# Counting eigenvalues by runs of rows: the bisection's Sturm counts rewritten, and row transposes moved into the first layer's last part

## The chip, the cores and the metric

The program runs on one core of one Trainium2 chip. The metric is the device time of one execution in microseconds (us), of which the median of several runs is given. TensorE (PE) multiplies matrices, VectorE (DVE) and ScalarE (ACT) work on 128 partitions element by element, GpSimd (POOL) does small work beside them, and SyncE (SP) issues the DMAs.

## The reference, cut to what matters

The network has four layers on 64 graphs of 128 nodes with 128 features, all with the same 128 x 128 adjacency matrix. Behind every layer stands a residual sum and a layer norm.

```python
x = _layernorm(x + _L0_gnn_ref(x, adj, ...))   # aggregation, two linear maps, two batch norms
x = _layernorm(x + _L1_gnn_ref(x, adj, ...))   # uses the eigenvectors of a matrix made from adj
x = _layernorm(x + _L2_gnn_ref(x, ..., adj, ...))
x = _layernorm(x + _L3_gnn_ref(x, adj, ...))   # ends in four LSTMs
# in _L1_gnn_ref:
L_norm = d_inv_sqrt[:, None] * L * d_inv_sqrt[None, :]
_, U = jnp.linalg.eigh(L_norm)
agg = jnp.einsum('mn,bnd->bmd', U.T, features)
h = jax.nn.relu(agg @ W1 + b1)
out = h @ W2 + b2
return jnp.einsum('nm,bmd->bnd', U, out)
```

The eigenvectors depend on the adjacency matrix alone, the first layer on x and the adjacency matrix. So both can be computed side by side.

## The kernel before, in words

The eigenproblem is solved in steps. A Householder reduction (k from 0 to 125) makes a tridiagonal matrix with the diagonal `diag` and the negated squared off-diagonal `noff2`, both held as 128 numbers in every partition. Partition p then looks for the p-th eigenvalue by itself. This is the bisection: three passes (`PASSES`), each with 15 probes (`PROBES`). A pass counts, for each probe, how many eigenvalues lie below it, as the number of negative pivots of the shifted matrix. The first pass uses 128 x 15 probes over all partitions and takes the rank from a sum over partitions on TensorE; the two others use each partition's own interval.

The pass before runs over the rows from both ends to the middle row `MID` (64): at each of 64 steps a reciprocal of the last pivot and a multiply-add for the one end (L802, L543) and the same for the other (L805, L543), each on 15 elements. All shifted rows are written ahead by one operation on 1920 elements (L795); behind the steps stand the sign test (L813) and the sum over rows (L814). Behind the first pass come L817, L819 and TensorE's sum at L1640.

Then two refinement rounds (`ROUNDS`) compute the eigenvector for the eigenvalue found (from L844 on). In the second one, `chain` puts the row statistics of the first layer's output (`row_stats`, L620) between the dependent steps. `finish_norm(FIRST)` hands the variance of 48 of the 64 graphs to ScalarE for a square root, `input_root(FIRST)` makes the reciprocal (L626), and ScalarE then scales these 48 rows of the second layer's first product (`scaled_rows`, L1372). Behind the round, VectorE works out the sign and length of the vector (up to L1017), which needs another square root of ScalarE (waited for at L1013), and `input_root(REST)` releases the other 16 graphs.

The order on each engine is written out by hand; every wait is a semaphore. While VectorE bisects, TensorE and ScalarE compute the first layer in three parts, by 16 groups of 4 graphs: part a (aggregation L1622, hidden product L1631, their copies and squares on ScalarE), the batch scale on POOL (13 dependent small operations, L439 to L451), part c (rectifier, second product L1649), a second batch scale, and part d (affine copy L1352, residual sum and transpose on TensorE L1660 and L1662, copy into X L1357). After part d, ScalarE takes a logarithm needed by the third layer (L1362), and then all 16 groups of rows are transposed (TensorE L1532, copies L1365). The second layer's first product (L1685) needs all of them, and its copies are the scaled rows. In the gaps of parts a, c and d small products for the back-transformation run (`wy_hop`, `wy_keep`).

Of the kernel before, what the change touches and what calls it, by code (L numbers as in the profile page):

```python
# [28 lines left out]
TPG = 4  # L29
# [31 lines left out]
FAR = 1e30  # L61
SMALL, HUGE = 1e-15, 1e15
# [19 lines left out]
def build(nc, x, adj, adj_t, cols, mats, wih, whh, edges, out):  # L82
    ctx = ExitStack()
    with ctx:
# [105 lines left out]
        attn = OT[:, 10 * E:12 * E].rearrange("p (c e) -> p c e", c=2)  # L190
        qs = [OT[:, 12 * E + h * GW:12 * E + (h + 1) * GW] for h in range(2)]
# [58 lines left out]
        def sc(j):  # L250
            return sm[:, j:j + 1]
# [254 lines left out]
        def _(dve):  # L506
# [275 lines left out]
            did(v.tensor_tensor(VB[:, :], VB[:, :], scr[:, :], ALU.max))  # L782
            link(v.tensor_tensor(sc(STEP), sc(HI), sc(LO), ALU.subtract))
# [6 lines left out]
            pv = pivots.rearrange("p (i w) -> p i w", w=PROBES)  # L790
            probe, cnt, cnt2 = sg[:, 64:64 + PROBES], sg[:, 80:80 + PROBES], sg[:, 48:48 + PROBES]
            for ps in range(PASSES):
                link(v.tensor_scalar(probe, (grid_idx if ps == 0 else probe_idx)[:, :], sc(STEP), sc(LO),
                                     ALU.mult, ALU.add))
                link(v.tensor_tensor(sh, diag[:, :].unsqueeze(2).to_broadcast([N, N, PROBES]),  # L795
                                     probe.unsqueeze(1).to_broadcast([N, N, PROBES]), ALU.subtract))
                dn = did(v.tensor_copy(pv[:, 0, :], sh[:, 0, :]))
                up = did(v.tensor_copy(pv[:, N - 1, :], sh[:, N - 1, :]))
                for i in range(1, MID + 1):
                    b = N - 1 - i  # L800
                    dve.wait_ge(s_vec, dn)
                    r_dn = did(v.reciprocal(cnt, pv[:, i - 1, :]))  # L802
                    dve.wait_ge(s_vec, up)
                    if b >= MID:
                        r_up = did(v.reciprocal(cnt2, pv[:, b + 1, :]))  # L805
                    dve.wait_ge(s_vec, r_dn)
                    dn = did(axpy(pv[:, i, :], cnt, noff2[:, i:i + 1], sh[:, i, :]))
                    dve.wait_ge(s_vec, r_up)
                    if b > MID:
                        up = did(axpy(pv[:, b, :], cnt2, noff2[:, b + 1:b + 2], sh[:, b, :]))  # L810
                need(dn)
                link(axpy(pv[:, MID, :], cnt2, noff2[:, MID + 1:MID + 2], pv[:, MID, :]))
                link(v.tensor_scalar(pivots, pivots, 0.0, None, ALU.is_lt))  # L813
                link(v.tensor_reduce(cnt, pivots.rearrange("p (i w) -> p w i", w=PROBES), AX.X, ALU.add))  # L814
# [13 lines left out]
            link(axpy(sc(LAM), sc(STEP), (PROBES + 1) / 2.0, sc(LO)))  # L828

# [5 lines left out]
            for rnd in range(ROUNDS):  # L835
# [80 lines left out]
                need(ins)  # L916
                did(v.tensor_tensor(inv2[:, 0, :], poly[:, 0, 1:N + 1], size, ALU.mult))
# [20 lines left out]
                if rnd == ROUNDS - 1:  # L938
                    input_root(FIRST)
# [297 lines left out]
        def _(act):  # L1237
# [83 lines left out]
            for s in range(G + 1):  # L1321
# [5 lines left out]
                if s:  # L1327
                    g = s - 1
                    o = OT[:, g * GW:(g + 1) * GW]
# [17 lines left out]
            for s in range(G + 1):  # L1347
                if s < G:
                    g = s
                    if g >= 2:  # L1350
                        act.wait_ge(d0["tr"], g - 1)
                    a.activation(buf[0][g % 2][:, :], OT[:, g * GW:(g + 1) * GW], ACT.Identity, scale=bnp[:, 4:5],  # L1352
                                 bias=bnp[:, 5:6]).then_inc(d0["affine"], 1)
                if s:
# [164 lines left out]
        def _(pe):  # L1519
# [134 lines left out]
            for h in WY_GAP1:  # L1654
                wy_hop(h)
            for g in range(G):
# [7 lines left out]
                ins.then_inc(d0["tr"], 1)  # L1664
                if g in WY_D:
                    wy_hop(WY_D[g])

            pe.wait_ge(c0["squared"], G)
            for g in range(G):
                pe.wait_ge(d0["added"], g + 1)  # L1670
                if g >= 2:
                    pe.wait_ge(f1["turned_copied"], g - 1)
                for k in range(TPG):
                    ins = turn(bank[1 + g % 2][:, k * N:(k + 1) * N], X[:, (g * TPG + k) * D:(g * TPG + k + 1) * D])
                ins.then_inc(f1["turned"], 1)
# [286 lines left out]
```

## Time and profile before

| | us |
|---|---|
| median of 3 runs | 1213.91 |
| lowest and highest run | 1212.46, 1215.34 |
| the profiled execution | 1215.09 |
| its span, first to last instruction | 1213.4 |
| busy in it: PE | 1027.2 |
| DVE | 913.8 |
| ACT | 612.5 |
| POOL | 246.1 |

All durations below are from the profiled execution, so sums are made against its 1215.09. Instructions of one engine can overlap by some hundredths of a microsecond. A time in square brackets behind a row is the idle time of the engine in front of it, with the instruction that ended it. A row can hold several equal instructions that follow each other (x8). A duration of a matmul is modelled.

### The profile page before, as it was taken

The numbers are of one execution on the slowest core, as the hardware profiler recorded it, in microseconds if no ns is written. First come the engines' busy times: TensorE is split into PE (matmuls) and PEld (weight loads), VectorE is DVE, ScalarE is ACT, GpSimd is POOL, SyncE is SP. The second block draws the span as 40 slices with busy tenths as digits, with TensorE's granted clock in tenths as the row PEclk, the third lists the DMA queues.
The fourth block names the chain that finished last, engine by engine and source line by source line (L and its number), as shares of the span: only waits on it lengthen the run. The fifth ranks groups of instructions, "written<-read, shape, count | busy, mean of one in ns | idle before, by whom it ended". The sixth has DMA issues, their size and how long they took to land.

```text
span 1213.4 us, 18341 instructions
## 1 busy us (share of the span) xinstructions
PE 1027.2 (85%) x4559; PEld 768.5 (63%) x4559; DVE 913.8 (75%) x4405; ACT 612.5 (50%) x1931; POOL 246.1 (20%) x796
## 2 busy tenths in 40 slices
PE   4888777777778867872499999999999999999996
PEld 3666666666666532552487988778844445667885
DVE  6999988888888999999778464877644445555776
ACT  2333333333335979670685432114687555555555
POOL 6444444444441010000000000000000000000396
PEclk9999999999999979896699999999999999999998
DMA  5000000000000000000100000000000000000013
GB/s 168 2 2 1 2 1 1 1 1 1 1 2 1 1 1 1 1 1 1 70 1 1 1 1 1 1 1 1 2 0 1 1 0 1 1 1 0 1 47 93
DMA packets 11674, 12.54 MB, mean 10 GB/s; under 512 B 688, under 2 KB 9136, under 8 KB 11312
## 3 DMA queue, kind: packets, MB, share of 16 engines
q1 hardware_dynamic: 11568, 11.37, 3.1%
q8 instruction: 37, 0.61, 0.2%
q14 instruction: 69, 0.57, 0.2%
HBM read 7.17 MB, written 4.19 MB: 9 GB/s over the span
## 4 chain that ended last, share of the span: by engine, by line
PE 50%; DVE 36%; ACT 6%; issue 5%; POOL 1%; DVEq 1%; ACTq 0%; POOLq 0%
PE bank L1898 13%; PE bank L1906 9%; PE bank L1529 6%; DVE whh_sb L543 5%; DVE RT L543 4%; DVE sm L543 3%; DVE sg L802 3%; PE bank L1770 2%; PE bank L1757 2%; ACT OT L1472 2%; DVE sm L733 2%; DVE sg L805 2%; PE bank L1808 2%; PE bank L1796 2%; DVE scr L538 1%
## 5 line engine op out<-in xcount | busy, mean ns | idle before, releaser
L1529 PE MATMUL bank<-RT 128*128 128x128 f32 (+62 forms) x504 | 173.0, 441 | 76.6 <-DVE RT L543 74.1
L1529 PEld LDWEIGHTS bank<-RT 128*128 128x128 f32 x504 | 126.6, 311 | 125.4 <-DVE RT L543 123.2
L1898 PE MATMUL bank<-H,wih_sb 128*128 128x256 f32 (+2 forms) x624 | 203.0, 474 | 2.1 <-ACT OT L1472 2.1
L1472 ACT ACTIVATE OT<-bank,bsum 128x256 f32<-128x256 f32 (+2 forms) x312 | 150.5, 565 | 92.9 <-PE bank L1906 77.6
L1898 PEld LDWEIGHTS bank<-H,wih_sb 128*128 128x128 f32 x624 | 117.3, 190 | 79.2 <-issue 49.0
L1259 ACT ACTIVATE colw<-buf,mt 128x1 f32<-128x1 f32 x126 | 37.2, 295 | 176.2 <-POOL mt L418 176.2
L1906 PE MATMUL bank<-OT,whh_sb 128*128 128x256 f32 (+2 forms) x384 | 113.8, 439 | 3.7 <-DVE OT L1164 3.7
L481 POOL TENSOR_TENSOR lnt<-stx 128x16 f32<-128x16 f32 x3 | 1.0, 336 | 551.6 <-DVE stx L1175 551.6
L1906 PEld LDWEIGHTS bank<-OT,whh_sb 128*128 128x128 f32 x384 | 72.0, 190 | 39.1 <-issue 13.6
L1529 PE MATMUL bank<-RT,buf 128*128 128x127 f32 (+62 forms) x252 | 84.8, 434 | 0.6 <-DVE buf L543 0.4
L1152 DVE TENSOR_TENSOR OT<-OT 128x256 f32<-128x256 f32 (+2 forms) x48 | 23.7, 495 | 73.4 <-ACT OT L1472 73.4
L543 DVE SCALAR_TENSOR_TENSOR whh_sb<-sg,noff,wih_sb 128x15 f32<-128x15 f32 x378 | 71.7, 231 | 0.3
L1582 PEld LDWEIGHTS bank<-RT 128*128 128x128 f32 x252 | 68.9, 333 | 0.0
L1529 PEld LDWEIGHTS bank<-RT,buf 128*128 128x128 f32 x252 | 66.0, 322 | 0.9 <-DVE buf L543 0.8
L410 POOL TENSOR_SCALAR colw<-colw,feed 128x1 f32<-128x1 f32 x125 | 37.9, 303 | 135.0 <-ACT WB L1257 135.0
L1582 PE MATMUL bank<-RT 128*128 128x1 f32 x252 | 65.3, 328 | 0.0
L1482 ACT ACTIVATE OT<-OT 128x512 f32<-128x512 f32 (+2 forms) x88 | 44.2, 518 | 30.7 <-DVE OT L1157 30.7
L1254 ACT ACTIVATE sm<-bank 128x1 f32<-128x1 f32 x126 | 21.6, 171 | 55.3 <-PE bank L1529 55.3
L1159 DVE TENSOR_TENSOR OT<-OT 128x512 f32<-128x512 f32 (+2 forms) x40 | 24.1, 603 | 32.3 <-ACT OT L1472 32.2
L802 DVE RECIPROCAL sg<-whh_sb 128x15 f32<-128x15 f32 x192 | 46.8, 244 | 0.3
L1649 PE MATMUL bank<-H,mat 128*128 128x512 f32 x64 | 34.2, 659 | 13.4 <-ACT H L1325 13.3
L1101 DVE SCALAR_TENSOR_TENSOR wide<-wide 128x1024 f32<-128x1024 f32 x16 | 19.6, 1225 | 31.0 <-ACT wide L1424 31.0
(479 smaller groups left out, 2481.2 us busy)
## 6 DMA issues: line engine op xcount, KB each, us to landing
out<-X SPq DMA_DIRECT2D x16, 256.0 KB, 2.3
wih_sb<-wih SPq DMA_DIRECT2D x1, 1024.0 KB, 4.9
whh_sb<-whh SPq DMA_DIRECT2D x1, 1024.0 KB, 7.0
mat<-mats SPq DMA_DIRECT2D x1, 704.0 KB, 4.6
adj_sb<-adj SPq DMA_DIRECT2D x1, 64.0 KB, 1.9
adjT_sb<-adj_t SPq DMA_DIRECT2D x1, 64.0 KB, 1.8
X<-x SPq DMA_DIRECT2D x4, 0.5 KB, 10.8
col<-cols SPq DMA_DIRECT2D x1, 23.0 KB, 1.7
```

Of the source, the lines that this page charges most:

```text
L410: gp.tensor_scalar(cw(FB), cw(SIG), TINY, below4[:, k + 2:k + 3], ALU.is_le, ALU.mult).then_inc(s_bs, 1)
L543: return v.scalar_tensor_tensor(out=o, in0=a, scalar=s, in1=b, op0=ALU.mult, op1=ALU.add)
L733: kap = did(v.scalar_tensor_tensor(out=sc(KAP), in0=sc(N1), scalar=sc(TAU), in1=sc(IR2), op0=ALU.mult, op1=ALU.mult))
L802: r_dn = did(v.reciprocal(cnt, pv[:, i - 1, :]))
L1259: a.activation(cw(MTV), V[:, k:k + 1], ACT.Copy, scale=mt[:, k:k + 1]).then_inc(s_scaled, 1)
L1472: ins = a.activation(cut(to, w), cut(gate_bank(w, h, j), w), GATE_FN[j], bias=bsum[:, 4 * (w - 1) + j:4 * (w - 1) + j + 1])
L1482: a.activation(cut(tanh_of(w, pair, h), w), cut(cell[h], w), ACT.Tanh).then_inc(m3["tanh_cell"], 1)
L1529: return t.matmul(dst, column.to_broadcast([N, N]), sel, start=True, stop=True)
L1582: t.matmul(bank[2][:, 0:1], A, XC, start=True, stop=True).then_inc(s_yc, 1)
L1649: ins = t.matmul(bank[1 + g % 2][:, :], mat[:, MAT["w2a"] + j * 128:MAT["w2a"] + (j + 1) * 128], H[:, g * GW + j * B * N:g * GW + j * B * ...
L1898: ins = t.matmul(cut(gate_bank(w, h, j), w), wih_sb[:, w - 1, j * D:(j + 1) * D], x_in, start=(w < SKIPS or i == 0 or j in (0, 2)), stop=( ...
L1906: ins = t.matmul(cut(gate_bank(w, h, j), w), whh_sb[:, w - 1, j * D:(j + 1) * D], cut(hprev[h], w), start=False, stop=(w < SKIPS or j in ( ...
```

## The change

A pass of the bisection no longer divides at every row. The rows of each half (64) are cut in 8 runs of 8 rows, which makes 16 runs. Within a run the characteristic polynomial obeys a linear recurrence in which two basis solutions are carried at once; all 16 runs, both solutions and all 15 probes are worked on by one operation (`LANE` is 15 x 2 x 8 = 240, a pair 480 elements). Then the true ratio of neighbouring values is carried from run to run, clamped at `RMAX` (`HALVES` is 8 steps, both halves together), the basis solutions are combined, and the eigenvalues below a probe are counted as the sign changes between neighbouring values. The two halves meet by adding the upper half's ratio into the last value. The matrix and the interval are scaled by `UP` ahead of it and back behind it.

Besides: in the second round, `input_root(FIRST)` stands ahead of the inversion, right behind the polynomial; the logarithm stands ahead of part a; part c's output goes into `hid(g, 0)` and no longer into `OT`, which the bisection uses now; and the transposes of group g - 2 and their copy stand between the groups of part d.

```diff
+HALVES = MID // 8
+LANE = PROBES * 2 * HALVES
...
+            link(v.tensor_scalar(sm[:, LO:HI + 1], sm[:, LO:HI + 1], UP, None, ALU.mult))
             link(v.tensor_tensor(sc(STEP), sc(HI), sc(LO), ALU.subtract))
...
+            did(v.memset(basis[:, 0, 0, :], 1.0))
+            did(v.memset(negs[:, 0:LANE], 0.0))
+            did(v.tensor_scalar(dj[:, :, 0:HALVES], by_run(diag[:, 0:MID]), UP, None, ALU.mult))
...
-                link(v.tensor_tensor(sh, diag[:, :].unsqueeze(2).to_broadcast([N, N, PROBES]),
-                                     probe.unsqueeze(1).to_broadcast([N, N, PROBES]), ALU.subtract))
...
-                    r_dn = did(v.reciprocal(cnt, pv[:, i - 1, :]))
...
-                    dn = did(axpy(pv[:, i, :], cnt, noff2[:, i:i + 1], sh[:, i, :]))
...
-                link(v.tensor_scalar(pivots, pivots, 0.0, None, ALU.is_lt))
-                link(v.tensor_reduce(cnt, pivots.rearrange("p (i w) -> p w i", w=PROBES), AX.X, ALU.add))
+                for rows_, out_ in (((0, 2), OT[:, LANE:3 * LANE]), ((2, RUN), rows2.rearrange("p j l -> p (j l)"))):
+                    count = rows_[1] - rows_[0]
+                    did(v.tensor_tensor(
+                        out_.rearrange("p (j w x) -> p j w x", w=PROBES, x=2 * HALVES),
+                        dj[:, rows_[0]:rows_[1], :].unsqueeze(2).to_broadcast([N, count, PROBES, 2 * HALVES]),
+                        probe.unsqueeze(1).unsqueeze(3).to_broadcast([N, count, PROBES, 2 * HALVES]), ALU.subtract))
+                did(v.memset(ratio, 0.0))
+                need(n[0])
+                link(v.tensor_tensor(basis[:, 1, 1, :], basis[:, 1, 0, :], basis[:, 0, 1, :], ALU.mult))
+                u_ready = did(v.tensor_tensor(wide480(terms[1]), lanes2(nj[:, 2, :]), wide480(pair_of(1)), ALU.mult))
...
+                for j in range(2, RUN):
+                    t_ready = did(v.tensor_tensor(terms[0].rearrange("p (c l) -> p c l", c=2),
+                                                  rows2[:, j - 2, :].unsqueeze(1).to_broadcast([N, 2, LANE]),
+                                                  basis[:, j - 1, :, :], ALU.mult))
+                    if j < RUN - 1:
+                        u_next = did(v.tensor_tensor(wide480(terms[1 + (j + 1) % 2]), lanes2(nj[:, j + 1, :]),
+                                                     wide480(pair_of(j)), ALU.mult))
+                    need(max(t_ready, u_ready))
+                    link(v.tensor_tensor(pair_of(j + 1), terms[0], terms[1 + j % 2], ALU.add))
+                    u_ready = u_next
+                    if j == RUN - 2:
+                        sc7 = did(v.tensor_tensor(wide480(scaled7), lanes2(nnext), wide480(pair_of(RUN - 1)), ALU.mult))
...
+                for m_ in range(HALVES):
+                    if m_:
+                        link(v.tensor_tensor(two[0], ends2[:, :, 0, :, m_],
+                                             by_lane[:, :, m_].unsqueeze(1).to_broadcast([N, 2, 2 * PROBES]), ALU.mult))
+                        link(v.tensor_tensor(two[1], two[0], ends2[:, :, 1, :, m_], ALU.add))
+                        at8, at7 = two[1][:, 0, :], two[1][:, 1, :]
...
+                    link(v.reciprocal(inv, at8))
+                    link(v.tensor_tensor(rat, inv, at7, ALU.mult))
+                    link(v.tensor_scalar(by_lane[:, :, m_ + 1] if m_ < HALVES - 1 else last_ratio, rat, RMAX, -RMAX,
+                                         ALU.min, ALU.max))
+                mixed = negs[:, LANE:].rearrange("p (j l) -> p j l", l=LANE)
+                link(v.tensor_tensor(mixed, basis[:, :, 0, :], ratio.unsqueeze(1).to_broadcast([N, RUN, LANE]), ALU.mult))
+                link(v.tensor_tensor(basis[:, :, 1, :], mixed, basis[:, :, 1, :], ALU.add))
...
+                link(v.tensor_scalar(mixed, basis[:, :, 1, :], 0.0, None, ALU.is_lt))
+                link(v.tensor_tensor(changes, negs[:, LANE:], negs[:, 0:RUN * LANE], ALU.not_equal))
+                link(v.tensor_reduce(small4[0][:, 0:0 + 60], changes[:, 0:4 * LANE].rearrange("p (a x) -> p a x", x=2 * HALVES), AX.X, ALU.add))
...
+                link(v.tensor_reduce(cnt, small4[0].rearrange("p (j w) -> p w j", w=PROBES), AX.X, ALU.add))
...
+            link(v.tensor_scalar(sm[:, LO:LAM + 1], sm[:, LO:LAM + 1], 1.0 / UP, None, ALU.mult))
...
                 need(ins)
+                if rnd == ROUNDS - 1:
+                    input_root(FIRST)
                 did(v.tensor_tensor(inv2[:, 0, :], poly[:, 0, 1:N + 1], size, ALU.mult))
...
                 chain(v.tensor_scalar(rup[:, hi], rup[:, hi], HUGE, -HUGE, ALU.min, ALU.max))
-                if rnd == ROUNDS - 1:
-                    input_root(FIRST)
...
+            act.wait_ge(s_ed, 6)
+            a.activation(log_adj[:, :], log_adj[:, :], ACT.Ln).then_inc(s_ln, 1)
+
             def wy_start():
...
-                    o = OT[:, g * GW:(g + 1) * GW]
+                    o = hid(g, 0)
...
-            for s in range(G + 1):
+            for s in range(G + 3):
...
+                if s >= 3:
+                    g = s - 3
+                    act.wait_ge(f1["turned"], g + 1)
+                    a.activation(group(V2, g), bank[1 + g % 2][:, :], ACT.Copy).then_inc(f1["turned_copied"], 1)
...
-            act.wait_ge(s_ed, 6)
-            a.activation(log_adj[:, :], log_adj[:, :], ACT.Ln).then_inc(s_ln, 1)
-            for g in range(G):
-                act.wait_ge(f1["turned"], g + 1)
-                a.activation(group(V2, g), bank[1 + g % 2][:, :], ACT.Copy).then_inc(f1["turned_copied"], 1)
...
                 ins.then_inc(d0["tr"], 1)
+                if g >= 2:
+                    turn_rows(g - 2)
...
+            turn_rows(G - 2)
+            turn_rows(G - 1)
             ask()
```

## Rows read from the trace of the kernel before

**Rows 1.** Chain that ended last, 380 to 640 us, shares of the stretch by line.
```profile
by line: DVE whh_sb L543 21.9%; DVE sg L802 12.0%; DVE sg L805 9.1%; ACT H L1372 6.4%; PE bank L1708 4.9%; PE bank L1718 4.6%; DVE stx L620 4.5%; DVE sg L814 4.0%; PE bank L1728 3.6%; DVE wih_sb L795 2.5%; DVE wih_sb L897 2.2%; issue 1.8%; 
```

**Rows 2.** Timeline of VectorE, borders of the passes (start us, us, instruction).
```profile
383.38 0.29 DVE L793 TENSOR_SCALAR sg<-grid_idx,sm 128x15 f32<-128x15 f32 x1
...
429.05 2.16 DVE L817 TENSOR_TENSOR wih_sb<-sg,edge_idx 128x1920 f32<-128x1920 f32 x1
...
434.31 0.29 DVE L793 TENSOR_SCALAR sg<-probe_idx,sm 128x15 f32<-128x15 f32 x1
...
478.95 0.23 DVE L823 TENSOR_SCALAR_CACHE_REDUCE scr<-sg,part_idx 128x15 f32<-128x15 f32 x1
...
479.67 0.29 DVE L793 TENSOR_SCALAR sg<-probe_idx,sm 128x15 f32<-128x15 f32 x1
...
525.34 0.29 DVE L844 TENSOR_SCALAR scr<-diag,sm 128x128 f32<-128x128 f32 x1
```

**Rows 3.** Groups of VectorE by line, 380 to 620 (busy us, mean ns).
```profile
L802 DVE RECIPROCAL sg<-whh_sb 128x15 f32<-128x15 f32 x192 | 46.8, 244 | 0.3
...
L814 DVE TENSOR_REDUCE sg<-whh_sb 128x15 f32<-128x1920 f32 x3 | 10.4, 3467 | 0.1
...
L795 DVE TENSOR_TENSOR wih_sb<-diag,sg 128x1920 f32<-128x1920 f32 x3 | 6.5, 2157 | 0.1
...
L813 DVE TENSOR_SCALAR whh_sb<-whh_sb 128x1920 f32<-128x1920 f32 x3 | 3.5, 1160 | 0.1
...
L819 DVE TENSOR_REDUCE scr<-wih_sb 128x128 f32<-128x1920 f32 x1 | 2.2, 2154 | 0.0
...
L920 DVE TENSOR_TENSOR whh_sb<-whh_sb,wih_sb 128x256 f32<-128x256 f32 x2 | 0.8, 416 | 0.0
```

**Rows 4.** Timeline of VectorE, starts that follow each other in the first round.
```profile
525.66 0.23 DVE L845 TENSOR_SCALAR gam<-scr 128x128 f32<-128x128 f32 x1
...
528.12 0.28 DVE L877 TENSOR_TENSOR whh_sb<-scr,whh_sb 128x128 f32<-128x128 f32 x1
528.33 0.28 DVE L878 TENSOR_TENSOR whh_sb<-whh_sb 128x127 f32<-128x127 f32 x1
```

**Rows 5.** Timeline of TensorE, end of part a and the count.
```profile
428.38 1.98 PE L1631 MATMUL bank<-buf,mat 128*128 128x512 f32 x4 [1.24 <-ACT buf L1294]
433.45 0.38 PE L1640 MATMUL bank<-ones,scr 128*128 128x1 f32 x2 [3.09 <-DVE scr L819]
```

**Rows 6.** Timelines of POOL and VectorE, start of the first batch scale.
```profile
434.89 1.99 POOL L439 TENSOR_SCALAR tot<-tot 128x2 f32<-128x2 f32 x1 [36.95 <-ACT feed L1316]
...
434.64 2.16 DVE L795 TENSOR_TENSOR wih_sb<-diag,sg 128x1920 f32<-128x1920 f32 x1
```

**Rows 7.** Timelines of ScalarE and TensorE, first layer's start and end.
```profile
379.67 0.60 ACT L1294 ACTIVATE buf<-bank 128x512 f32<-128x512 f32 x1 [4.06 <-PE bank L1622]
...
531.31 1.28 ACT L1362 ACT_TABLE_LOAD   x1
532.60 0.42 ACT L1362 ACTIVATE log_adj<-log_adj 128x256 f32<-128x256 f32 x1
...
542.09 1.12 PE L1532 MATMUL bank<-identw,X 128*128 128x128 f32 x8 [0.29 <-ACT H L1365]
```

**Rows 8.** Timeline of VectorE, second round and the wait behind it.
```profile
578.67 0.29 DVE L917 TENSOR_TENSOR whh_sb<-wih_sb,whh_sb 128x128 f32<-128x128 f32 x1
...
586.64 0.44 DVE L626 RECIPROCAL rstd<-lnt 128x48 f32<-128x48 f32 x1
...
599.72 0.16 DVE L1013 RECIPROCAL sm<-sm 128x1 f32<-128x1 f32 x1 [3.24 <-ACT sm L1381]
```

**Rows 9.** Timeline of ScalarE, the second layer's scaled rows.
```profile
587.12 12.48 ACT L1372 ACTIVATE H<-bank,rstd 128x128 f32<-128x128 f32 x48 [10.03 <-DVE rstd L626]
...
600.76 4.23 ACT L1372 ACTIVATE H<-bank,rstd 128x128 f32<-128x128 f32 x16 [0.97 <-DVE rstd L626]
```

**Rows 10.** Windows, 602 to 604 (busy us by engine, granted clock, DMA).
```profile
602.00:604.00 2.00, 1.99 (x10) 1.78 (x8) 0.44 (x2) 2.00 (x9) 0.00 (x0) 0.50 0.00 0
```

More of the change, by code:

```diff
@@ L61 @@
 FAR = 1e30
+HALVES = MID // 8
+LANE = PROBES * 2 * HALVES
+UP = 512.0
+RMAX = 5e9
 SMALL, HUGE = 1e-15, 1e15
@@ L190, in build @@
         attn = OT[:, 10 * E:12 * E].rearrange("p (c e) -> p c e", c=2)
+        basis = OT[:, 0:RUN * 2 * LANE].rearrange("p (j c l) -> p j c l", c=2, l=LANE)
+        ends2 = OT[:, (RUN - 1) * 2 * LANE:(RUN + 1) * 2 * LANE].rearrange("p (r c l m) -> p r c l m", r=2, c=2, m=HALVES)
+        scaled7 = OT[:, RUN * 2 * LANE:(RUN + 1) * 2 * LANE]
+        negs = OT[:, (RUN + 1) * 2 * LANE:(RUN + 1) * 2 * LANE + (RUN + 1) * LANE]
+        rows2 = OT[:, (RUN + 1) * 2 * LANE + LANE:][:, 0:(RUN - 2) * LANE].rearrange("p (j l) -> p j l", l=LANE)
+        terms = [OT[:, ((RUN + 1) * 2 + RUN - 1 + 2 * k) * LANE:][:, 0:2 * LANE] for k in range(3)]
+        ratio = OT[:, ((RUN + 1) * 2 + RUN + 5) * LANE:][:, 0:LANE]
+        small4 = [OT[:, ((RUN + 1) * 2 + RUN + 6) * LANE:][:, k * 64:k * 64 + 60] for k in range(4)]
+        changes = OT[:, LANE:LANE + RUN * LANE]
+        drow, nrow, nnext = qdn, qup, rdn[:, 0:2 * HALVES]
         qs = [OT[:, 12 * E + h * GW:12 * E + (h + 1) * GW] for h in range(2)]
@@ new lines, in _ @@
+                need(sc7)
+                by_lane = ratio.rearrange("p (l m) -> p l m", m=HALVES)
+                two = [q.rearrange("p (r l) -> p r l", r=2) for q in small4[0:2]]
+                inv, rat = small4[2][:, 0:30], small4[3][:, 0:30]
+                last_ratio = small4[3][:, 30:60]
+                for m_ in range(HALVES):
[4 more added lines that the diff above has]
+                        at8, at7 = two[1][:, 0, :], two[1][:, 1, :]
+                    else:
+                        at8, at7 = ends2[:, 0, 1, :, 0], ends2[:, 1, 1, :, 0]
+                    link(v.reciprocal(inv, at8))
+                    link(v.tensor_tensor(rat, inv, at7, ALU.mult))
+                    link(v.tensor_scalar(by_lane[:, :, m_ + 1] if m_ < HALVES - 1 else last_ratio, rat, RMAX, -RMAX,
+                                         ALU.min, ALU.max))
@@ L815, in _ @@
+                link(v.tensor_tensor(small4[0], small4[0], small4[1], ALU.add))
+                link(v.tensor_reduce(cnt, small4[0].rearrange("p (j w) -> p w j", w=PROBES), AX.X, ALU.add))
                 if ps == 0:
@@ L1351, in _ @@
                         act.wait_ge(d0["tr"], g - 1)
-                    a.activation(buf[0][g % 2][:, :], OT[:, g * GW:(g + 1) * GW], ACT.Identity, scale=bnp[:, 4:5],
+                    a.activation(buf[0][g % 2][:, :], hid(g, 0), ACT.Identity, scale=bnp[:, 4:5],
                                  bias=bnp[:, 5:6]).then_inc(d0["affine"], 1)
-                if s:
+                if 1 <= s <= G:
                     g = s - 1
@@ L1655, in _, with turn_rows @@
                 wy_hop(h)
+            pe.wait_ge(c0["squared"], G)
+            def turn_rows(g):
+                pe.wait_ge(d0["added"], g + 1)
+                if g >= 2:
+                    pe.wait_ge(f1["turned_copied"], g - 1)
+                for k in range(TPG):
+                    ins = turn(bank[1 + g % 2][:, k * N:(k + 1) * N], X[:, (g * TPG + k) * D:(g * TPG + k + 1) * D])
+                ins.then_inc(f1["turned"], 1)
             for g in range(G):
@@ L1664, in _ @@
                 ins.then_inc(d0["tr"], 1)
+                if g >= 2:
+                    turn_rows(g - 2)
                 if g in WY_D:
                     wy_hop(WY_D[g])
[L1668 to L1675, printed above, removed]
+            turn_rows(G - 2)
+            turn_rows(G - 1)
             ask()
```

42 lines of the change are left out of this document (27 added, 15 removed).

## Prediction

> **What bounds the kernel now.** I read the chain of work that ended last first, cut to the stretch 380 to 640 us, because the change lies there. There the reader is to see that VectorE carries the stretch: the pivot steps of the bisection (L543, L802, L805) hold 43% of it, with the last counts at L814 4% more [rows 1]. Next comes VectorE's timeline, for the borders of its stages [rows 2]: pass 1 from 383.38 to 429.05 (45.67 us), the count through TensorE, pass 2 from 434.31 to 478.95 (44.64 us), pass 3 from 479.67, and the first refinement round from 525.34. TensorE and ScalarE compute the first layer meanwhile. It ends at 542.09 + 1.12 = 543.2 [rows 7], long before its products are scaled from 587.12 on. Last come the two rows of ScalarE after it [rows 9]: 48 row scalings from 587.12, released by the root that VectorE makes at 586.64, then a wait of 3.24 us of VectorE for ScalarE at 599.72 [rows 8], then 16 row scalings from 600.76. So a microsecond off the passes is a microsecond off the end, until something else is late.
>
> **Prices.** They come from groups of VectorE's instructions [rows 3]. Two inputs: 1920 elements 2.157 us, 256 elements 0.416, hence 0.15 us + 1.045 ns an element: 480 cost 0.65, 240 cost 0.40, 1440 cost 1.65. Both inputs of the 2.157 row are broadcast, so a broadcast costs nothing. One input against a number: 1.160 for 1920. A sum over contiguous data: 2.154 for 1920; read with a step, 3.467, which is 1.73 ns an element. Reciprocal: 0.244 for 15 elements and 0.44 for 48 [rows 8], so 0.33 for 30. An instruction that waits for the one before starts 0.03 after its end (525.34 + 0.29, next at 525.66); one that doesn't starts 0.07 before its end (528.12 + 0.28, next at 528.33) [rows 2, 4]. The trace has no comparison of two tensors, no clearing of 240 elements and no small product with two stepped inputs; I bound them below by the contiguous price and above by 1.73 ns, and take 1.73 for what is stepped.
>
> **One new pass.** Probes 0.33, as now. Shifted rows, 480 and 1440 elements without a wait, 0.58 + 1.58, and the cleared ratio with its wait 0.2 (estimated): 2.4. The first values of the two solutions: 240, 480, 240: 0.43 + 0.58 + 0.43 = 1.44. The recurrence over j: five steps of two free products and a waited sum of 480, 0.58 + 0.58 + 0.68 = 1.84, so 9.2; the last step 0.68 + 0.68; the ninth row's scaling 0.58; together 11.1. The carried ratio, eight dependent steps: reciprocal 0.36, product 0.23, clamp 0.23 = 0.82, and seven times also two 60-element operations at 0.29: 8 x 0.82 + 7 x 0.57 = 10.55. The tail: three two-input operations of 1920 at 2.19, the sign test 1.19, two sums of 960 at 1.18, four small ones 0.97: 11.1. Sum with probes 37.3 (0.33 + 2.4 + 1.44 + 11.1 + 10.55 + 11.1 = 36.9, and 0.4 for rounding up the small ones). Against 44.64 a pass saves 7.3. Removed are some 256 operations of 15 elements; what comes is about 73, of which 22 have 480 elements or more.
>
> **Ahead and behind the passes.** One waited scaling of two bounds, 0.19, two clearings, four stepped scalings of 64 elements at about 0.18 and four tiny copies: 1.7 us, so pass 1 starts at 385.1. After the passes one scaling back, 0.19.
>
> **Pass 1 meets TensorE.** It counts at 385.1 + 37.3 = 422.4; pass 1 was 1.03 longer than pass 2, and I charge that again: 423.4. The rank (two operations of 1920, 4.4 us up to TensorE's row at 433.45) is ready at 427.8. But TensorE takes the count only after the last hidden product, which ends at 428.38 + 1.98 = 430.36; it then idled 3.09 us for VectorE [rows 5]. So pass 1 gives 3.09 us and not 5.6, and VectorE gets a wait of about 2.6 us that it hadn't; behind it stand only passes 2 and 3. Pass 2 starts at 434.31 - 3.09 = 431.2, pass 3 at 431.2 + 37.3 + 0.72 = 469.2, and the first round at 525.34 - 3.09 - 2 x 7.34 + 0.19 = 507.8: 17.6 earlier.
>
> **The rounds.** Their instructions stay. The root for the first 48 rows moves ahead of the inversion, from 586.64 to where L917 starts, 578.67 [rows 8]: it is 8.0 earlier within the round and costs VectorE nothing, as its order alone changes. ScalarE starts on the 48 rows at 578.67 - 17.6 + 0.48 = 561.5 and needs 12.5: 574.0. VectorE comes to its wait for ScalarE's square root at 599.72 - 3.24 - 17.6 = 578.9, when ScalarE is long free: the 3.24 us go too. What is late next is VectorE itself, through the sign of the vector, to the last 16 rows. They start at 600.76 - 17.6 - 3.24 = 579.9, 20.8 earlier, and everything behind them is the same work [rows 9].
>
> **The first layer's edits.** The logarithm with its table load, 0.42 + 1.28 = 1.70 [rows 7], goes into ScalarE's idle 4.06 us before 379.67; without that cover it would push ScalarE's first part, and so pass 2, by 1.7. The transposes go between the groups of the last part. ScalarE gets a third job for each group; behind its wait stands the next group's affine copy, and behind that TensorE's next group. SP only gets the weights' load earlier; POOL's order is as before. Without any saving this part ends at 543.2, against the 561.5 at which its product is needed: 18 us of cover. I count it at nothing; if the cover goes, each further microsecond costs one.
>
> After the logarithm the trace shows only copies on the same table. A second load would cost at most 1.28, on the path to pass 2; I take 0. By the Trainium skill, ScalarE: Activation LUTs, section Table sets, cheap functions such as relu, copy and identity are in every set; by that no load is added, and no run here shows it for the square.
>
> **The sum.** The profiled execution took 1215.09, of which 1213.4 are its span. 1215.09 - 20.8 = 1194.3; from the median of the runs, 1213.91, which is 1.18 lower, it is 1193.1. I forecast 1193.7, between them.
>
> **Rivals.** (1) POOL is held up. The first of POOL's small steps for the batch scales took 1.99 us, for two numbers in each partition, and it ended with VectorE's 2.16 us operation (434.64 to 436.80) [rows 6]. The new passes are full of such operations, and POOL has 26 dependent steps inside passes 2 and 3. If each loses one 0.65 us operation, and some eight of them one of 2.19, the layer ends 26 x 0.65 + 8 x 1.5 = 29 us later, at 572; ScalarE's 48 rows then start 11 us after 561.5 and end at 585, 6 us behind VectorE's arrival at 578.9. With the hold-ups between nothing and this the loss lies between 0 and 6: 1197. Against it: the ratio chain, 10.5 us of a pass, is all short operations, and whatever the layer loses up to 18 us is covered. The Trainium skill, SBUF — State Buffer, section SBUF: two separate sides, says that VectorE with two SBUF inputs and GpSimd lock each other out of a shared port pair for a whole instruction; the 1.99 us row agrees. By that rule this rival, at its price of 1197, is what happens if every step meets a long operation.
>
> (2) Slower than before: the new operands, cut in rows of 16 or 240 and broadcast, run at the stepped price. One pass has about 17,280 elements in two-input operations; at 1.73 instead of 1.045 ns it costs 11.8 more, 49.1. Pass 2 then starts 6.2 later than now, passes 2 and 3 take 8.9 more, and with the 3.24 still won the end is 12 later: 1226. It decides from 1.50 ns an element on (0.45 x 3 x 17,280 = 23.4 us, which is the 20.8 and the 2.6 that pass 1 has to spare). For it speaks the 3.467 row; against it the 2.157 and 0.416 rows, of which the first has both inputs broadcast.
>
> (3) The wait for the square root stays, because TensorE, which is cold there (granted clock 0.50 [rows 10], the 1.2 GHz level), feeds the 48 rows late: 1196.9. Against it: the rows' groups came at ScalarE's pace from 587.12 on.
>
> (4) The dependent small operations, about 46 in a pass, are 0.08 dearer: pass 41, which eats pass 1's spare too: 1193.7 + 2 x 3.7 + 1.1 = 1202. (5) The stepped ones cost only the contiguous price: pass 35.3, 1189.7.
>
> **How the numbers follow.** Forecast 0.60, (1) 0.12, (2) 0.07, (3) 0.07, (4) 0.10, (5) 0.04. The shift can also let TensorE leave its low level, granted at 602 [rows 10], a little earlier or later behind the last 16 rows: 2 us either way, an estimate. The range 1187 to 1203 takes in all but (2) and the edge of (4). A change of 0.2%, 2.4 us, is about what a measurement of this kernel can tell from none. Faster 0.91, within 0.2% 0.02 (the far edge of (4)), slower 0.07.
>
> **What would show it.** Right: probes of passes 2 and 3 about 38.0 apart; VectorE waiting 2 to 3 us for TensorE before pass 2; the first round near 507.8; no wait ahead of the reciprocal behind the square root; the last 16 rows near 579.9. Wrong: two-input operations of 480 elements well over 0.65; POOL's scale steps stretched so far that ScalarE's 48 rows start on TensorE and not on the root; a table load in ScalarE's first part.

## The result, and the profile after

| | before | changed | forecast |
|---|---|---|---|
| median, us | 1213.93 (1212.46 to 1215.34, 4 runs) | 1193.14 (1192.51 to 1195.62, 4 runs) | 1193.7 (1187 to 1203) |
| ratio to before, 95% interval | | 0.9833 [0.9814, 0.9851] | 0.983 |
| profiled execution, us | 1215.09, span 1213.4 | 1195.62, span 1193.9 | 1194.3 |
| last 16 row scalings start, us | 600.76 [rows 9] | 580.98 | 579.9 |

The change takes 20.8 us off the median. The two profiled executions differ by 19.5, and the profiled one of the changed kernel is the slowest of its four. One execution of each kernel was profiled. These 14 differ by 0.7 us at the end of the first stage, which no edit touches, and by some 3 us behind the last 16 rows (span less their start: 609.6 to 612.9). So below, stages are compared by a distance: from the first operation behind the reduction to tridiagonal form (the first of the two products with `identw`, 376.09 before and 376.70 after) to the start of the last 16 rows. It is 224.67 us before and 204.28 after, 20.39 less. "By distance" always means this one.

VectorE's timeline of the changed kernel, borders of its stages (start us, us, instruction, idle time before and its releaser), which answers to [rows 2]:

```profile
385.53 0.29 DVE L839 TENSOR_SCALAR sg<-grid_idx,sm 128x15 f32<-128x15 f32 x1
...
424.41 2.16 DVE L898 TENSOR_TENSOR wih_sb<-sg,edge_idx 128x1920 f32<-128x1920 f32 x1
426.60 2.15 DVE L900 TENSOR_REDUCE scr<-wih_sb 128x128 f32<-128x1920 f32 x1
431.62 0.22 DVE L557 SCALAR_TENSOR_TENSOR sm<-bank,sm 128x1 f32<-128x1 f32 x1 [2.86 <-PE bank L1723]
...
432.06 0.29 DVE L839 TENSOR_SCALAR sg<-probe_idx,sm 128x15 f32<-128x15 f32 x1
...
469.47 0.23 DVE L904 TENSOR_SCALAR_CACHE_REDUCE scr<-sg,part_idx 128x15 f32<-128x15 f32 x1
...
470.18 0.29 DVE L839 TENSOR_SCALAR sg<-probe_idx,sm 128x15 f32<-128x15 f32 x1
...
508.79 0.29 DVE L926 TENSOR_SCALAR scr<-diag,sm 128x128 f32<-128x128 f32 x1
...
562.16 0.45 DVE L640 RECIPROCAL rstd<-lnt 128x48 f32<-128x48 f32 x1
...
579.88 0.16 DVE L1095 RECIPROCAL sm<-sm 128x1 f32<-128x1 f32 x1
```

A pass is 469.47 - 432.06 = 37.41 us, against 44.64. The wait for TensorE ahead of pass 2 is there (2.86), and the reciprocal behind the square root waits for nothing. VectorE's groups by line between 380 and 620 give the new prices (busy us, mean ns; the mean of L862 holds three slow ones of pass 1, to which a run below comes back):

```profile
L862 DVE TENSOR_TENSOR OT<-OT 128x480 f32<-128x480 f32 x18 | 12.4, 689 | 0.1
...
L879 DVE RECIPROCAL OT<-OT 128x30 f32<-128x30 f32 x24 | 8.2, 342 | 0.8
...
L875 DVE TENSOR_TENSOR OT<-OT 128x60 f32<-128x60 f32 x21 | 5.6, 268 | 0.7
...
L880 DVE TENSOR_TENSOR OT<-OT 128x30 f32<-128x30 f32 x24 | 4.7, 194 | 0.8
...
L892 DVE TENSOR_REDUCE OT<-OT 128x60 f32<-128x960 f32 x3 | 3.5, 1153 | 0.1
```

TensorE at the end of part a [rows 5], then ScalarE's first layer and second layer [rows 7, 9]:

```profile
429.48 1.98 PE L1714 MATMUL bank<-buf,mat 128*128 128x512 f32 x4 [1.24 <-ACT buf L1379]
431.30 0.28 PE L1723 MATMUL bank<-ones,scr 128*128 128x1 f32 x2
```

```profile
376.24 1.28 ACT L1347 ACT_TABLE_LOAD   x1
377.53 0.42 ACT L1347 ACTIVATE log_adj<-log_adj 128x256 f32<-128x256 f32 x1
380.28 0.60 ACT L1379 ACTIVATE buf<-bank 128x512 f32<-128x512 f32 x1 [2.34 <-PE bank L1705]
...
546.82 0.60 ACT L1446 ACTIVATE H<-bank 128x512 f32<-128x512 f32 x1 [0.32 <-PE bank L1615]
547.43 1.28 ACT L1332 ACT_TABLE_LOAD   x1
560.33 0.24 ACT L1332 ACTIVATE lnt<-lnt 128x48 f32<-128x48 f32 x1 [11.61 <-DVE lnt L557]
562.65 12.52 ACT L1455 ACTIVATE H<-bank,rstd 128x128 f32<-128x128 f32 x48 [2.08 <-DVE rstd L640]
...
580.98 4.24 ACT L1455 ACTIVATE H<-bank,rstd 128x128 f32<-128x128 f32 x16 [2.74 <-DVE rstd L640]
```

The logarithm sits in ScalarE's idle time and no second table is loaded in part a, for the squares neither. But the first layer's last copy on ScalarE ends at 547.4, later than the 543.8 of before (TensorE's last transpose ended at 543.2 there [rows 7]), although most of its transposes no longer stand behind it. The cause is on POOL. Its second batch scale took 3.92 us before (493.01 to 496.93) and takes 9.89 now. One step of before, and the timelines of POOL and VectorE after:

```profile
493.33 0.19 POOL L440 TENSOR_TENSOR tot<-tot 128x1 f32<-128x1 f32 x1
...
496.76 1.92 POOL L454 TENSOR_TENSOR tot<-tot 128x1 f32<-128x1 f32 x1
498.76 2.12 POOL L455 TENSOR_TENSOR tot<-tot 128x1 f32<-128x1 f32 x1
...
496.46 2.17 DVE L884 TENSOR_TENSOR OT<-OT 128x1920 f32<-128x1920 f32 x1
498.67 2.16 DVE L885 TENSOR_TENSOR OT<-OT 128x1920 f32<-128x1920 f32 x1
```

Each of the two steps after, on one number in each partition, ends 0.05 us behind the VectorE operation that it met.

### The profile page after: what moved, and what is told of

It reads as the page before. It is cut to its first block, busy times and chain, and to the rows that moved or that the text cites. A ratio compares the mean times of both kernels' runs of the same rounds, so it can differ in the third digit from the quotient of the medians.

```text
span 1193.9 us, 17786 instructions
## 1 busy us (share of the span) xinstructions
PE 1024.5 (86%) x4559; PEld 768.8 (64%) x4559; DVE 890.3 (75%) x3856; ACT 613.0 (51%) x1931; POOL 259.0 (22%) x796
## 4 chain that ended last, share of the span: by engine, by line
PE 52%; DVE 32%; ACT 8%; issue 6%; POOL 1%; DVEq 1%; ACTq 0%; POOLq 0%
PE bank L1988 13%; PE bank L1996 9%; PE bank L1612 6%; DVE RT L557 4%; DVE sm L557 3%; PE bank L1860 2%; PE bank L1847 2%; ACT OT L1555 2%; DVE sm L747 2%; PE bank L1898 2%; PE bank L1886 2%; DVE scr L552 2%; ACT H L1384 2%; PE bank L1933 1%; PE bank L1836 1%
## 5 line engine op out<-in xcount | busy, mean ns | idle before, releaser
L1343 ACT ACTIVATE VB<-VR,mt 128x127 f32<-128x127 f32 (+62 forms) x126 | 41.9, 333 | 0.0
L421 POOL TENSOR_SCALAR colw<-RT,feed 128x1 f32<-128x1 f32 x125 | 32.8, 263 | 34.6 <-DVE RT L557 34.5
```

The lines of the kernel that those rows point to most:

```text
L421: gp.tensor_scalar(cw(XT4), XC, below2[:, k + 2:k + 3], 2.0, ALU.mult, ALU.mult).then_inc(s_xt, 1)
L1343: a.activation(VB[:, k + 1:N], VR[k % 2][:, k + 1:N], ACT.Copy, scale=mt[:, k:k + 1]).then_inc(s_scaled, 1)
```

## The experiments

The theory: the gain is two full passes of VectorE, so much of pass 1 as TensorE lets through, and the 3.24 us wait for the square root; everything else is covered. The rivals: the layer's edits or POOL carry part of it, and the covers are thinner than they look.

**The root's move.** The two lines go back behind the clamps:

```
-                if rnd == ROUNDS - 1:
-                    input_root(FIRST)
                 did(v.tensor_tensor(inv2[:, 0, :], poly[:, 0, 1:N + 1], size, ALU.mult))
...
+                if rnd == ROUNDS - 1:
+                    input_root(FIRST)
                 chain(v.tensor_tensor(gam[:, :], qdn[:, :], qup[:, :], ALU.add))
```

> The changed kernel with one part undone: the root for the first 48 rows of the second layer stands again at its old place, behind the clamps of the inversion. Theory: in the changed kernel the root ends at 562.16 + 0.45, and VectorE passes the wait for ScalarE's square root without waiting (579.88). With the root 8.0 us later, ScalarE's 48 rows run from 570.6 to 583.2, the square root of the norm from 583.2, and the reciprocal behind it starts at 583.5: the wait is back with about 3.5 us and the end is 3.6 us later, 1196.7 us. Rival: the wait in the old kernel came from TensorE's feeding and not from the root; then undoing the move costs nothing, 1193.1.

Measured 1196.85 us, ratio 0.9863 [0.9847, 0.9879]: 3.7 more than the changed kernel. ScalarE's 48 rows start at 570.04, and VectorE's timeline has the wait again:

```profile
582.68 0.16 DVE L1095 RECIPROCAL sm<-sm 128x1 f32<-128x1 f32 x1 [3.27 <-ACT sm L1464]
```

By distance the last 16 rows come 207.46 - 204.28 = 3.18 us later. The wait hangs on the root's place.

**The first layer's edits.** The logarithm goes back behind part d, and so do the transposes with their copies:

```
             for g in range(G):
...
-                if g >= 2:
-                    turn_rows(g - 2)
                 if g in WY_D:
                     wy_hop(WY_D[g])
-            turn_rows(G - 2)
-            turn_rows(G - 1)
+            for g in range(G):
+                turn_rows(g)
```

> The changed kernel with the edits of the first layer undone: the logarithm stands behind the last part again, and the row transposes run behind it and not between its groups. Theory: the last part starts at 506.4 as in the changed kernel (behind the second batch scale) and needs its old 45.4 us (497.8 to 543.2 before), so the layer ends at 551.8, 5 us later than in the changed kernel and still 10 us ahead of the root at 562.16: 1193.1, no difference. Rival: the interleaving carries part of the gain; if TensorE's products for the 48 rows come late or at its low level, ScalarE's 48 rows start on TensorE and the end moves with them, 1195 to 1198.

Measured 1194.28, ratio 0.984 [0.9825, 0.9856], with the changed kernel at 0.9833 [0.9814, 0.9851]: no difference. The layer's last copy ends at 551.47, and ScalarE still waits 6.50 us there for VectorE:

```profile
559.27 0.24 ACT L1332 ACTIVATE lnt<-lnt 128x48 f32<-128x48 f32 x1 [6.50 <-DVE lnt L557]
```

By distance this kernel is even 0.54 us ahead of the changed one (203.74): its wait for TensorE ahead of pass 2 is 2.25 and not 2.86. More on that below.

**Everything but the passes.** The kernel before with all hunks of the change except those inside the bisection.

> The kernel before with everything of the change except the bisection: old pivot steps, but the root moved, the logarithm early, the transposes interleaved. Theory: only the 3.24 us wait for the square root goes, 1213.9 - 3.2 = 1210.7; POOL's second batch scale takes its old 3.9 us, and the layer ends near 534. Rival: the parts share their gain with the passes, and without the new passes the root alone brings nothing, 1213.9; or the layer's edits bring more, below 1209.

Measured 1210.9, ratio 0.9974 [0.9966, 0.9983]: 3.2 us, the wait alone. The distance is 221.34, 3.33 less than before. The passes then hold the other 17 us (221.34 - 204.28). POOL's second batch scale takes 4.01 us here, with the layer's edits and without the new passes; so its stretch comes with the passes.

**TensorE's order at the count.** The block that counts stands ahead of the step's hidden product:

```
+                if s == COUNTED:
+                    ask()
+                    t.matmul(bank[0][:, 0:1], scr[:, :], ones[:, 0:1], start=True, stop=True).then_inc(s_pe, 1)
                 if s:
                     g = s - 1
                     pe.wait_ge(a0["agg_copied"], g + 1)
...
-                if s == COUNTED:
...
```

> The changed kernel, with one thing more: TensorE takes pass 1's count ahead of the last hidden product and not behind it. Theory: VectorE's 2.86 us wait ahead of pass 2 is TensorE's order alone; the rank is ready at 428.75, TensorE is idle from 428.2 to 429.48 there, so pass 2 starts at about 429.6 instead of 432.06, and all that follows is VectorE's: 2.5 us less, 1190.6. Rival: the saved time is given back behind the passes, because the first layer or TensorE's products for the 48 rows are late next: 1193.

Measured 1191.03 (1190.92 to 1192.55, 5 runs), ratio 0.9816 [0.9801, 0.9832]. TensorE's timeline shows the count ahead of the last product:

```profile
428.41 0.38 PE L1710 MATMUL bank<-ones,scr 128*128 128x1 f32 x2 [0.49 <-DVE scr L900]
429.16 1.98 PE L1717 MATMUL bank<-buf,mat 128*128 128x512 f32 x4 [0.37 <-ACT buf L1379]
```

Pass 2 starts at 429.28, the distance is 201.81, 2.47 less than the changed kernel's. VectorE's wait ahead of pass 2 falls from 2.86 to 0.48, which is what it was before the change. So what pass 1 lost was TensorE's order, and nothing behind gave it back.

**What holds POOL up.** The first two operations of the tail are cut into four each:

```
-                link(v.tensor_tensor(mixed, basis[:, :, 0, :], ratio.unsqueeze(1).to_broadcast([N, RUN, LANE]), ALU.mult))
+                for r in range(0, RUN, 2):
+                    part = did(v.tensor_tensor(mixed[:, r:r + 2, :], basis[:, r:r + 2, 0, :],
+                                              ratio.unsqueeze(1).to_broadcast([N, 2, LANE]), ALU.mult))
+                need(part)
...
```

> The changed kernel, with the first two operations of each pass's tail (1920 elements, two inputs, 2.16 us each) cut into four of 480 each. Theory: a step of POOL waits for the one VectorE operation with two inputs that it meets, to its end. POOL's second batch scale met the two uncut operations with its second and third step (1.92 and 2.12 us, both ending with them); cut, no step waits longer than one operation of 0.65, so these two steps come under 0.8 us and the scale of 9.89 us falls to about 7. Each pass gets 0.45 longer (four overlapped operations are 2.42 instead of 2.19, twice), passes 2 and 3 lie on the path: 0.9 more, 1194.0. Rival: POOL only gets a share of a common bandwidth; then cutting leaves the scale at 9 to 10 us, since the same elements move.

Measured 1195.75, ratio 0.9844 [0.9825, 0.9864]; the distance is 205.13, 0.85 more, as the longer passes ask (the median is 2.6 higher; the further 1.8 don't show in this distance). POOL's timeline, and VectorE's sign test:

```profile
495.99 0.29 POOL L453 TENSOR_SCALAR tot<-tot 128x1 f32<-128x1 f32 x1 [52.03 <-ACT feed L1433]
496.37 0.19 POOL L454 TENSOR_TENSOR tot<-tot 128x1 f32<-128x1 f32 x1
496.63 0.51 POOL L455 TENSOR_TENSOR tot<-tot 128x1 f32<-128x1 f32 x1
...
501.86 1.01 POOL L465 TENSOR_TENSOR bnp<-col,bnp 128x1 f32<-128x1 f32 x1
...
501.66 1.16 DVE L895 TENSOR_SCALAR OT<-OT 128x1920 f32<-128x1920 f32 x1
```

The scale falls to 6.88 us while VectorE moves the same elements: no step waits longer than the operation that it meets. That is the rule of the Trainium skill, SBUF — State Buffer, section SBUF: two separate sides, which says that the two engines take the shared ports for a whole instruction and don't divide them; the trace agrees. Operations with two inputs aren't the only ones: the last step (1.01) ends 0.05 us behind the sign test, which has one tensor as its input.

**What POOL does to VectorE.** In pass 1 of the changed kernel the 480-element operations took 0.79 to 0.91 us from 396.5 on, and 0.65 elsewhere. POOL's seven mask products ran there:

```profile
396.07 5.76 POOL L440 TENSOR_TENSOR wide<-buf,wide 128x128 f32<-128x128 f32 x7 [19.78 <-ACT buf L1352]
...
396.47 0.91 DVE L862 TENSOR_TENSOR OT<-OT 128x480 f32<-128x480 f32 x1
```

One wait holds them back:

```
             pool.wait_ge(wy["copied"], 1)
+            pool.wait_ge(a0["squared"], NC0 * 7)
             for j in range(LEVELS):
```

> The changed kernel, with POOL's seven mask products (5.76 us from 396.07, beside VectorE's 480-element operations, which took 0.80 to 0.91 there and 0.65 elsewhere) held back until ScalarE has finished its seventh group, about 402.4, so that they meet the chain of small ratio operations. Theory: the stretch is POOL's doing: all 480-element operations of pass 1 fall to 0.65, the recurrence ends 1.4 us earlier, the masks take about 3 us and slow the small operations by some 0.5. The rank is ready about 1 us earlier and waits that much longer for TensorE: 1193.1, nothing at the end. Rival: the stretch comes with the place in pass 1 (ScalarE or TensorE beside it): the operations keep 0.80 to 0.91.

Measured 1193.89, ratio 0.9835 [0.9821, 0.985]: nothing at the end. The masks, and three of VectorE's operations, one in the recurrence and two of the small ones beside the masks:

```profile
405.48 3.10 POOL L441 TENSOR_TENSOR wide<-buf,wide 128x128 f32<-128x128 f32 x7 [29.84 <-ACT bank L1394]
...
397.62 0.65 DVE L863 TENSOR_TENSOR OT<-OT 128x480 f32<-128x480 f32 x1
...
406.53 0.38 DVE L881 TENSOR_TENSOR OT<-OT 128x30 f32<-128x30 f32 x1
...
407.36 0.45 DVE L874 TENSOR_TENSOR OT<-OT 128x60 f32<-128x60 f32 x1
```

All 480-element operations now take 0.65 or 0.66. While the masks run, two operations on 30 elements take 0.38 instead of 0.20 and three on 60 take 0.41 to 0.45 instead of 0.27. So of the 1.46 us that the recurrence gains 0.82 are given back inside the pass, and the rest goes into the wait for TensorE. Such durations don't simply add up: side by side a mask product took 0.82 us (5.76 for seven), less than the 0.44 that it takes beside small operations (3.10 for seven) and the 0.65 of a 480-element operation together.

**How thick the layer's cover is.** Dependent copies on ScalarE ahead of part d, 15 or 38:

```
             act.wait_ge(c0["scaled"], 1)
+            for k in range(15):
+                a.activation(bank[7][:, :], mat[:, 0:GW], ACT.Copy).then_inc(s_late, 1)
+                act.wait_ge(s_late, k + 1)
             for s in range(G + 3):
```

> The changed kernel with 15 dependent copies of 128x512 on ScalarE ahead of the first layer's last part, about 10 us. Nothing of the result comes from them. Theory: the first layer ended at 547.4 in the changed kernel and its product is first needed at the root, 562.65; a layer that ends at about 557 is still covered: 1193.1. Rival: some of the gain hangs on the layer (TensorE's products come late or in its low level), so a part of the 10 us shows: 1196 or more.

> As the run before, with 38 copies, about 25 us. Theory: the layer ends at about 572.5, 10 us behind the root; ScalarE's 48 rows start on TensorE at about 573.5 and end at 586, the square root of the norm then takes until 586.4, and the reciprocal that started at 579.88 starts at 586.5: 6.6 us later, 1199.7. It tells how far the cover goes: 13 to 15 us at the root, and one more at the square root. Rival 1: no cover at all, 1218. Rival 2: the layer still isn't late, 1193.1.

The 15 copies took 9.46 us and the time is 1193.13, ratio 0.9832 [0.9816, 0.9847]: covered, as expected. The distance is 0.53 us more, of which 0.51 is already there at pass 2's start, ahead of the copies. The 38 took 24.01, and the time is 1205.75, ratio 0.9936 [0.9921, 0.9951]: 12.6 us more than the changed kernel, not 6.6. The expectation looked for the delay at ScalarE's 48 rows. It sits earlier. ScalarE with 15 copies, then ScalarE and VectorE with 38:

```profile
560.32 0.24 ACT L1333 ACTIVATE lnt<-lnt 128x48 f32<-128x48 f32 x1 [1.43 <-DVE lnt L558]
...
570.62 1.28 ACT L1333 ACT_TABLE_LOAD   x1
571.92 0.24 ACT L1333 ACTIVATE lnt<-lnt 128x48 f32<-128x48 f32 x1
...
572.26 0.45 DVE L641 RECIPROCAL rstd<-lnt 128x48 f32<-128x48 f32 x1 [8.23 <-ACT lnt L1333]
572.63 0.23 DVE L1002 TENSOR_TENSOR whh_sb<-wih_sb,whh_sb 128x128 f32<-128x128 f32 x1
```

The square root of the variance for the 48 rows stands behind the layer's last copy on ScalarE, with a table load ahead of it. The moved root waits for it, and VectorE's whole inversion is queued behind the root. So the cover is the 11.61 us of idle time that ScalarE has ahead of that square root in the changed kernel (1.43 are left with 15 copies), plus the 1.6 us between the square root's end (560.57) and the root (562.16): 13.2 us. Beyond it each microsecond costs a whole one: 24.0 - 13.2 = 10.8, and the distance grew by 214.94 - 204.28 = 10.7. (The medians are 12.6 apart, the two profiled executions 9.9; the difference is scatter outside this stretch.)

**TensorE kept busy.** After the change, as before, TensorE stands still ahead of the vector's transpose (574.65 to 580.84) and runs the first group behind it at a granted clock of 0.50, the 1.2 GHz level. The third number from the end of a window's row is the granted clock:

```profile
582.00:584.00 2.00, 2.00 (x9) 1.73 (x9) 0.58 (x2) 2.00 (x10) 0.00 (x0) 0.50 0.37 156
```

Extra products into a free bank keep it busy:

```
+            pe.wait_ge(f1["lin_copied"], FIRST.stop // TPG)
+            for k in range(10):
+                t.matmul(bank[3][:, :], ident, V2[:, 0:GW], start=True, stop=True)
             ask()
             turn(bank[0][:, 0:N], Z[:, :]).then_inc(s_pe, 1)
```

> The changed kernel, with ten products of 128x512 on TensorE into a free bank, behind the products for the second layer and ahead of its wait for the vector, so that it is busy from 575.2 to about 580. Nothing of the result comes from them. Theory: TensorE stands still from 574.65 to 580.84 in the changed kernel and is granted 0.50 from 582 to 588; kept busy, the first group (2.04 us) and its second product (1.91 us) run at 1.05. ScalarE's last 16 rows still hold the first group's relu to 585.0, so 1.6 us of the two products' 1.85 come through: 1191.5. Rival 1: ScalarE's rows decide alone, 1193.1. Rival 2: the ten products are at the low level themselves, run past 580.84, and push the vector's transpose: 1195 or more.

Ten products took 8.85 us and held the transpose back until 584.08. Still the time is 1193.26, ratio 0.9834 [0.9819, 0.9849]: the clock stayed at 1.00, the 2.4 GHz level, and the first groups made up for it. With the early count and the later masks as well:

> The changed kernel with the early count, the later masks and the busy TensorE together. Theory: they add up where each lies on the path: the early count 2.1 to 2.5, the masks now up to 0.5 more (the rank comes earlier, TensorE's previous product ends at 428.2), the warm TensorE 1.6: 1193.1 - 4.4 = 1188.7. Rival: the gains share one stretch, for instance ScalarE's rows become the bound: 1190.5.

Measured 1191.0, ratio 0.9811 [0.9797, 0.9826], no more than the early count gives. Then five products instead of ten:

> The kernel with a busy TensorE again, with five extra products of 128x512 instead of ten. With ten they took 8.85 us and held the vector's transpose back by 3 us (584.08), which the full clock behind it gave back. Theory: five take 4.4 us, until 579.8, and the clock stays at full; the transpose runs at once, and ScalarE's first relu starts behind its 16 rows at 585.2 instead of 586.82. Against the changed kernel 1.6 to 1.8 us less: 1191.4. Rival: the clock falls again before the first group, or the rows of ScalarE hold more than the first group: 1193.1.

Measured 1193.72, ratio 0.9832 [0.9817, 0.9848]: nothing, the rival. The transpose runs at once, but the clock falls during the first group, and the second group runs at the low level:

```profile
582.41 1.31 PE L1801 MATMUL bank<-U,H 128*128 128x128 f32 x8 [0.21 <-issue]
585.87 2.05 PE L1801 MATMUL bank<-U,H 128*128 128x128 f32 x8 [2.15 <-ACT buf L1482]
...
582.00:584.00 2.00, 1.51 (x10) 1.06 (x9) 0.52 (x2) 2.00 (x10) 0.00 (x0) 0.81 0.36 152
...
586.00:588.00 2.00, 2.00 (x10) 2.00 (x11) 0.00 (x0) 1.29 (x5) 0.00 (x0) 0.50 0.00 0
```

A mean of 0.81 over these 2 us means that the clock fell from 1.00 to 0.50 at about 583.2, half a microsecond before the group ended (583.72) and TensorE's wait for ScalarE began. So that wait isn't what lowered it. Ahead of the fall TensorE had run the five products (575.10 to 579.66), stood still for 1.12 us and run the transpose and the small products behind it.

> Early count, later masks and five extra products together. Theory: the run with ten products gave 1191.0, no better than the early count alone, because the ten products took back what the clock gave; with five the 1.6 us come: 1189.3. Rival: 1191, the early count alone is all that there is.

Measured 1190.13 (1189.23 to 1192.01, 4 runs), ratio 0.9807 [0.9791, 0.9823]. Here the clock stayed at 1.00 through the first group and the wait behind it:

```profile
579.26 1.13 PE L1802 MATMUL bank<-U,H 128*128 128x128 f32 x8 [0.21 <-issue]
582.72 1.13 PE L1802 MATMUL bank<-U,H 128*128 128x128 f32 x8 [2.33 <-ACT buf L1483]
...
582.00:584.00 2.00, 1.28 (x11) 1.31 (x12) 0.00 (x0) 2.00 (x6) 0.00 (x0) 1.00 0.00 0
```

The fourth group starts 587.54 - 577.76 = 9.78 us behind the last 16 rows, against 592.41 - 580.98 = 11.43 in the changed kernel: the 1.6 us came (the early count alone has 11.04 there). At the end the 0.9 us against the early count alone can't be told from scatter. By its median this is the fastest kernel of the study; its slowest run (1192.01) is below the changed kernel's fastest (1192.51). The early count carries nearly all of that.

## Why the prediction was right, and where it was off

The time, the sign and the range held, and the three parts of the gain are each shown by a run or a row: the passes (17 us), the root's move (3.2 to 3.7 us) and the layer's edits (nothing). Step by step:

- **Prices.** Right, where POOL stands still. 480 elements with two inputs took 0.65 (0.65 expected), 1920 took 2.16 (2.157), 60 took 0.268 (0.29), the reciprocal of 30 0.342 (0.33), the two sums of 960 1.153 (1.18). Rival (2), the stepped price, is out: broadcast rows of 16 cost nothing extra.
- **One new pass.** 37.41 against 37.3: ahead of the recurrence 0.33 + 2.51 + 1.46, recurrence 11.11, ratio chain 10.87 (10.55 expected, the largest difference), tail 11.13. Rivals (4) and (5) are out with it. Probes of passes 2 and 3 are 38.12 apart (38.0). The prediction counts 22 operations of 480 elements or more in a pass; the timeline has 27. No term of the sum hangs on that count.
- **Ahead of the passes.** The probes come 1.54 us later behind the first stage than before ((385.53 - 376.70) - (383.38 - 376.09)); 1.7 was expected.
- **Pass 1.** The mechanism held: it gives what TensorE lets through, and the early count shows that TensorE's order is all of it. Charging pass 1 once more for its 1.03 us was right in kind, and the held-back masks show whose time it is: POOL's. In size it was 1.47 now (38.88 against the 37.41 of pass 2). The rank was ready at 428.75 (427.8 expected), the wait 2.86 (2.6).
- **The logarithm counted at nothing.** ScalarE's own idle time took it, as said. But part a's last product ended at 431.46 and not at 430.36; 0.61 of that is the first stage of this execution, and 0.44 is TensorE's first 16 products, 3.41 us instead of 2.97. The products are slower in every kernel with the logarithm ahead of part a; that it makes them slower isn't shown. Pass 2's start, counted like the distance from the first product with `identw`, comes 2.86 us earlier and not 3.09: about half of what is missing in the sum (20.39 by distance against 20.8).
- **The first layer and POOL.** The step that failed is the cover. The prediction let the layer end at 543.2 at the latest and gave it 18 us. It ended at 547.4, because rival (1) came true in part: the two batch scales took 8.4 and 9.9 us instead of 6.0 and 3.9, 8.3 us more together where the rival's bound was 29. And the point at which the layer is needed is not the product but ScalarE's square root of the variance, at 560.3, with a table load ahead of it. The cover was 13.2 us, and the root's move ahead of the inversion put VectorE itself behind it. Rival (1) had the same point wrong: for a layer that ends at 572 it counted 6 us, and the kernel with 38 copies, whose layer ended at 570.6, lost 10.7. (Its price of 1197 is the middle of 0 and 6; every step meeting a long operation would have been 1199.7 by its own sum.) In the changed kernel no time was lost by this; the margin was smaller than claimed, and without the interleaved transposes (layer's end at 551.5) it would be some 8 us (6.50 and 1.6). That each microsecond past the cover costs one was right, and the run with 38 copies shows it.
- **The wait for the square root.** Gone as forecast; rival (3) is out, ScalarE's 48 rows start on the root.
- **The end.** The last 16 rows start at 580.98 against 579.9. Of the 1.08, 0.61 is the first stage's scatter; 0.23 is pass 1's part and 0.2 the two passes'. That the median came out at 1193.1, the sum's result from the median before, is in part luck: by distance 0.4 us of the gain is missing, and the scatter behind hides it.

## What to carry to other kernels

A long chain of tiny dependent operations can be replaced by fewer, wider ones even where they touch several times the elements, as long as the wide ones are priced from rows of the same shape; what the chain's end meets on another engine then sets how much of the first link counts, and reordering that engine's queue is the cheapest next step. When an operation moves ahead in an engine's order, follow what it waits for, not only what waits for it: the cover is measured to that wait. And wide operations on VectorE can hold up a small step on POOL until they end (0.19 became 2.12 us here), so the same small steps on an untouched engine can take two and a half times as long (3.92 to 9.89 us). POOL's products slow VectorE in turn (0.65 to 0.91).

## What was not expected of the hardware

- POOL and VectorE slowed each other at large and small sizes: POOL's seven mask products took 5.76 us beside 480-element operations and 3.10 beside small ones; VectorE's 480-element operations 0.79 to 0.91 instead of 0.65, its 60-element ones 0.41 to 0.45 instead of 0.27, its 30-element ones 0.38 instead of 0.20.
- TensorE's first 16 products of the first layer took 2.90 and 2.97 us in the two kernels with the logarithm at its old place and 3.01 to 3.62 in the twelve with it ahead of part a. They wait for nothing that the trace shows. Whether the table load or something else that moved does it, no run separates.
- Behind the same five extra products TensorE's granted clock fell to 0.50 in one kernel, during the first group behind the transpose, and stayed at 1.00 in another, through that group and a wait of 2.33 us behind it. The two differ only in what ran earlier; which part of that decides is open.
